# Output projection one slot earlier, and its row sums ahead of the older block's rounding

## The diff under test

The four quarters of the output projection of block i-1 stand behind projection slots 6 to 9 instead of 7 to 10. The mean and variance of its result are taken ahead of the rounding of block i-2 on VectorE instead of behind it. No instruction is added, and no wait is changed.

```diff
             if at:
                 kv(i, 0)
+            if wb:
+                wo(i - 1, 0)
             if pj:
                 proj(i + 1, 7)
             if at:
                 kv(i, 1)
             if wb:
-                wo(i - 1, 0)
+                wo(i - 1, 1)
...
             if pj and i >= 0:
                 proj(i + 1, 8)
             if wb:
-                wo(i - 1, 1)
+                wo(i - 1, 2)
             if pj:
                 t.wait_ge(v_qr, i + 2)
                 transp("q", i + 1, QR[:])
                 if i >= 0:
                     proj(i + 1, 9)
             if wb:
-                wo(i - 1, 2)
+                wo(i - 1, 3)
             if ln:
                 t.wait_ge(a_ln1, i + 3)
                 transp("ln", i + 2, LNB[:])
             if pj and i >= 0:
                 proj(i + 1, 10)
-            if wb:
-                wo(i - 1, 3)
...
+            if wb:
+                b = i - 1
+                q = 17 * (b % 2)
+                v.wait_ge(t_wo, b + 1)
+                if b >= 2:
+                    v.wait_ge(a_ln2, b - 1)
+                v.bn_stats(SA2[:, q:q + 6], bank(5))
+                v.bn_stats(SA2[:, q + 6:q + 12], bank(6))
+                v.drain()
+                v.bn_aggr(SA2[:, q + 12:q + 14], SA2[:, q:q + 12]).then_inc(v_l2, 1)
             if has(i - 2):
                 b = i - 2
...
                 v.tensor_scalar(XQ[:], XS[:], MAGIC, ST3[:, q + 18:q + 19],
                                 op0=ALU.subtract, op1=ALU.mult).then_inc(v_xq, 1)
-            if wb:
-                b = i - 1
...
-                v.bn_aggr(SA2[:, q + 12:q + 14], SA2[:, q:q + 12]).then_inc(v_l2, 1)
             prep(i, 3)
```

## What the kernel has to compute

```python
def attn(x):                            # x: layernorm of the input, per token
    q, k = rope(x @ Wq, x @ Wk); v = x @ Wv; g = x @ Wg
    o = chunked_retention(q, k, v)      # masked scores in a chunk, state S between chunks
    o = o * rsqrt(mean(o * o) + 1e-5) * g_norm_w
    return (o * silu(g)) @ Wo           # Wo: [2048, 1024]
x = x + layernorm(attn(layernorm(x)))
x = x + layernorm(ffn(layernorm(x)))    # ffn rounds its input to 8 bits per token:
# act_quant(x): s = 127 / max|x|;  round(x * s) / s
```

## Where the time went without the edit

| | before |
|---|---|
| median of 3 runs | 2235.04 us |
| profiled execution, its own time | 2237.17 us |
| its span on the slowest core | 2235.6 us |
| spans of the 8 cores | 2217.7 to 2235.6 us |
| TensorE matmul busy | 2033.7 us (91%) |
| VectorE busy | 1662.3 us (74%) |
| ScalarE busy | 1306.8 us (58%) |
| GpSimd busy | 445.8 us (20%) |

### One profiled run, no edit

How to read it: one execution, slowest core, us unless ns; L and a number is a source line. 1 busy time by engine, 2 the same in 40 slices (tenths; PEclk the granted TensorE clock), 3 DMA queues, 4 the chain that set the end, 5 groups by cost and what they waited for, 6 DMA issues and landing times. The chain is left out here.

```text
span 2235.6 us, 37827 instructions; the slowest of 8 cores (2217.7 to 2235.6 us)
## 1 busy us (share of the span) xinstructions
PE 2033.7 (91%) x11906; PEld 1039.7 (47%) x11906; DVE 1662.3 (74%) x2409; ACT 1306.8 (58%) x1887; POOL 445.8 (20%) x592
## 2 busy tenths in 40 slices
PE   1899999999899999999983489899999999999997
PEld 0455555444455555555541344345454545454554
DVE  1367767787888888888874387678777878787774
ACT  0467776767666665666651475655555556665540
POOL 1123323232332333323322000000000000000102
PEclk8899999999999999999996699999999999999998
DMA  9955665656564453453444201111222221111123
GB/s 176 178 129 157 161 188 153 201 163 202 161 185 131 137 147 119 135 156 121 131 134 164 93 15 32 28 32 46 47 47 47 48 48 48 43 39 38 41 55 75
DMA packets 88050, 237.61 MB, mean 106 GB/s; under 512 B 9371, under 2 KB 17947, under 8 KB 87599
## 3 DMA queue, kind: packets, MB, share of 16 engines
q1 hardware_dynamic: 70303, 184.86, 25.9%
q0 software_dynamic: 17552, 50.34, 13.7%
HBM read 201.60 MB, written 50.34 MB: 113 GB/s over the span
## 5 line engine op out<-in xcount | busy, mean ns | idle before, releaser
L425 PE MATMUL PS<-WBIG,XT 128*128 128x512 bf16 x3072 | 732.1, 384 | 30.9 <-DMA WBIG<-wv 27.0
L1097 PE MATMUL PS<-XQF,WBIG 128*128 128x512 bf16 (+2 forms) x2304 | 493.0, 358 | 13.9 <-DVE A L1247 13.2
L1114 PE MATMUL PS<-WBIG 128*128 128x512 fp8e4 (+2 forms) x2112 | 495.4, 379 | 5.6 <-DVE WBIG L1253 5.5
L425 PEld LDWEIGHTS PS<-WBIG,XT 128*128 128x128 bf16 x3072 | 291.6, 99 | 333.6 <-issue 47.2
L1223 DVE SCALAR_TENSOR_TENSOR A<-PS,CWB,A 128x510 f32<-128x510 f32 (+2 forms) x288 | 198.0, 688 | 191.4 <-ACT A L1156 191.0
L1097 PEld LDWEIGHTS PS<-XQF,WBIG 128*128 128x128 fp8e4 x2304 | 222.8, 98 | 243.2 <-issue 30.7
L1114 PEld LDWEIGHTS PS<-WBIG 128*128 128x128 bf16 (+2 forms) x2112 | 224.0, 107 | 234.4 <-issue 12.8
L1156 ACT ACTIVATE A<-PS,CWB 128x510 f32<-128x510 f32 (+2 forms) x288 | 209.7, 728 | 209.9 <-PE PS L1097 209.8
L511 PE MATMUL PS<-WBIG,OGT 128*128 128x512 bf16 x1024 | 243.0, 381 | 7.5 <-ACT OGT L637 6.8
L1247 DVE SCALAR_TENSOR_TENSOR A<-PS,CWB,A 128x510 f32<-128x510 f32 (+2 forms) x288 | 198.5, 689 | 17.7 <-DVE A L1223 0.5
L1168 ACT ACTIVATE WBIG<-A 128x510 bf16<-128x510 f32 (+2 forms) x288 | 166.0, 576 | 37.6 <-DVE A L1247 36.3
(11 more groups left out here) (119 smaller groups left out, 2641.4 us busy)
## 6 DMA issues: line engine op xcount, KB each, us to landing
WST<-w1t SPq DMA_DIRECT2D x64, 512.0 KB, 5.7
WST<-w2t SPq DMA_DIRECT2D x64, 512.0 KB, 5.1
XL<-x SPq DMA_DIRECT2D x32, 512.0 KB, 6.7
XS<-x POOLq DMA_DIRECT2D x32, 512.0 KB, 7.6
x1s<-XS SPq DMA_DIRECT2D x32, 512.0 KB, 3.2
FFO<-x1s POOLq DMA_DIRECT2D x24, 512.0 KB, 5.5
y<-FFO SPq DMA_DIRECT2D x24, 512.0 KB, 2.6
CTB<-cq SPq DMA_DIRECT2D x32, 256.0 KB, 2.8
```

Of the source, the lines that this page charges most:

```text
L425: mm = t.matmul(bank(n % 3), XT[:, (b % 2) * D + c * 128: (b % 2) * D + (c + 1) * 128], W[:, c * wm + off:c * wm + off + 512], start=(c == ...
L1097: mm = t.matmul(hbank(st)[:, 0:n2], W1F[:, c * 4096 + k * 128: c * 4096 + (k + 1) * 128], xqf(w, c, 0, n2), start=(c == 0), stop=(c == 7))
L1114: mm = t.matmul(obank(o)[0:m, hf * 512:(hf + 1) * 512], ych(w, c, 128 * j, 128 * j + m), W2F[:, c * 1024 + hf * 512: c * 1024 + (hf + 1) * ...
```

## Timing with the edit

The kernel now needs 0.73% less time.

The changed kernel took 2218.31 us (median of 4 runs, 2216.94 to 2222.09) against 2234.76 us for the kernel before in the same comparison: a ratio of 0.9927, 95% interval 0.991 to 0.9944, or 16.4 us less.

A forecast was written before the change was run, and what follows sets the result against it. TensorE was taken as the bound in the attention stage's steady turns, idle while waiting for ScalarE's normalisation; about 9, about 3 and 2 us, together 14 us off 2235.04, gave 2221 us, 8 times in 10 between 2210 and 2235.

The forecast's parts named there:

- The freed banks: Attention stage: sums moved ahead by 3.33 us, ScalarE's pass up to about 1.8 us earlier, shortening TensorE's 16.2 us wait.
- Both halves together: Last quarter ends near 816.4, too late for sums at 815.05; quarters moved earlier end near 814.3, so VectorE need not wait.
- The last turns: End of attention stage: about 3 of the longest wait's 4.9 us saved, plus an estimated 2 us from the tail.
- an earlier tail: After the last turns: an earlier pass starts the chain of residual addition and normalisation sooner, an estimated 2 us.
- the ordinary waits: TensorE's waits for ScalarE's normalising pass, without the longest: about 9 of 11.3 us saved.
- The feared loss: TensorE stalls at the first quarter, rounding slips: some 0.5 us in each of 30 turns, about 2250 us; slower: chance 0.08.
- two small margins: 0.8 us on TensorE before the first quarter, 0.7 us on VectorE between the last quarter's end and the sums.

The follow-up runs named there:

- the slots alone: Against the kernel before: the projection's quarters behind slots 6 to 9, the sums still behind the rounding; 2251.18 us, ratio 1.007.

## Review

### Why the prediction was right, and where its reasons fell short

The forecast was 2221 us, 14 us less; 2218.3 us was measured. The main cause of the outcome is one half of the change, the sums of the projection's result standing ahead of the rounding of the older block on VectorE: with that alone the kernel took 2217.4 us, ratio 0.9923 (0.9907 to 0.9939), against 0.9927 for the whole change. It works through ScalarE's normalising pass, which frees the two banks of TensorE's outputs and comes earlier, and the time falls in three places: turns 17 to 30 of the attention stage, its last turns, and turns 9 to 16.

**The freed banks: right.** It was argued that TensorE's outputs wait for the pass that empties the two banks they share with the older block, and that earlier sums take most of that wait away. "Up to about 1.8 us" earlier was forecast for the pass; counted from the transpose of the keys, which comes once a turn, it started 5.9 to 6.0 us behind on average in turns 17 to 30 and no longer 7.5 to 7.8 us. The wait, 12.0 to 18.1 us on each core, disappeared on all of them. In turns 17 to 30, where it was TensorE's only wait of weight, it was 7.0 us on the median core before (9.0 us on the slowest), and the median core gained 6.4 us: nearly every turn now takes 33.4 to 33.6 us, where before two in three took 34.2 us or more. A turn of the kernel before with this wait, on VectorE, GpSimd, ScalarE and TensorE (start, length, engine, line; in brackets the idle time before it and what ended it):

```profile
957.86 0.21 DVE L925 BATCH_NORM_AGGREGATE SM<-SM 128x2 f32<-128x12 f32 x1
958.03 0.75 DVE L810 TENSOR_SCALAR WT<-WST,WSC 128x1024 fp8e4<-128x1024 f32 x1
958.23 0.63 POOL L404 TENSOR_SCALAR SM<-SM 128x1 f32<-128x1 f32 x1 [12.42 <-DVE SM L925]
958.89 1.28 DVE L813 SCALAR_TENSOR_TENSOR WT<-WST,WSC,WT 128x1024 fp8e4<-128x1024 f32 x1
959.01 1.59 POOL L407 TENSOR_TENSOR SM<-SM,NEGH 128x1 f32<-128x1 f32 x1
...
960.78 0.26 POOL L410 TENSOR_SCALAR SM<-SM 128x1 f32<-128x1 f32 x1 [0.18 <-POOL SM L407]
961.19 1.21 ACT L663 ACTIVATE XS<-PS,SM 128x1024 f32<-128x1024 f32 x1 [1.87 <-POOL SM L410]
962.29 0.59 ACT L603 ACTIVATE QKS<-PS 128x512 f32<-128x512 f32 x1
962.54 0.22 PE L464 MATMUL PS<-VT,ABM 128*128 128x128 bf16 x1 [0.59 <-ACT XS L663]
...
963.11 0.69 DVE L777 TENSOR_TENSOR RP<-QKS,CTB 128x512 bf16<-128x512 f32 x1 [1.73 <-ACT QKS L603]
```

The late pass holds up two engines here: TensorE for 0.59 us, and VectorE for 1.73 us, because the copy of the query projection (L603) stands behind the pass in ScalarE's stream. VectorE, late already, is made later, and by the order of its stream so are its next sums; that this loop adds to the loss was not isolated. In these turns that second wait fell from 18.2 us (slowest core before) to 0.8 us (slowest core after). The prediction named only the first of the two.

**Both halves together: not needed.** It was said that the last quarter of the output projection ends too late for the moved sums, and so its four quarters were put one slot ahead as well. With the sums moved alone VectorE waited 32.5 us in all for the last quarter, the pass started as early as with both, and the time was the same, 2217.4 us. With the quarters moved alone the kernel was slower, 2251.2 us: the second half of the state update then stands behind the first quarter, VectorE waits up to 0.7 us for it in a turn, and TensorE's wait for the pass in turns 17 to 30 grew from 7.0 to 12.0 us on the median core. The step from the first wait to the second was read from the rows; with both halves moved VectorE has the first wait too (7.9 us in those turns) and loses nothing by it.

In the whole change the earlier quarters bring nothing that can be measured, and turns 1 to 8, where nothing waited for the pass, take 2.7 us more. The prediction had no such cost. They are 3.5 us longer with the quarters moved alone, and 1.6 us with the sums moved alone, where three of the eight cores stayed at the old 268.9 us. Part of it shows as a wait: on every core of the kernels with earlier quarters, and on none of the others, TensorE waits 1.4 to 1.7 us in these turns for ScalarE to copy one transpose out before it may write the next, because the last quarter no longer stands between the two. How the rest divides stays open.

**The last turns: near in size, another mechanism.** About 3 us were put down for a shorter wait of TensorE for the pass (4.9 us), and 2 us for an earlier tail; 6.7 us were gained. The first of the two terms failed: the 4.9 us gave way, on every core, to 4.2 or 4.3 us at the same place, in which TensorE waits for VectorE's mask (`PE PS L464 <- DVE ABM L769` in the waits after), so that some 0.6 us was won there. What counts most is the order of two transfers. Before, on the slowest core:

```profile
PE PS L496 <- DVE OT L894: 18.6, 1, 18.6
```

```profile
1165.92 0.33 SPq L295 DMA_DIRECT2D WBIG<-wq  x1
...
1167.65 0.96 POOL L351 DMA_DIRECT2D XS<-x  x1 [1.90 <-ACT XS L663]
...
1184.19 0.69 DVE L855 BATCH_NORM_STATS2 SM<-XS 128x6 f32<-128x512 f32 x1 [13.35 <-DMA XS<-x]
```

The earlier pass lets the residual's transfer (XS<-x) be issued 1.2 us ahead of the 4 MB weight load (WBIG<-wq) and no longer 1.7 us behind it. From issue to use it then takes 7.6 us and not 16.5 us. VectorE, which waits for it, comes sooner to the outputs that TensorE transposes next, and that wait of TensorE fell from 18.6 to 12.5 us. With the old order put back in turns 30 to 32 alone the kernel took 2227.3 us, the transfer stood behind the load again and took 16.8 us. With the pass left early and only the transfer held back behind the load, the last turns took 94.2 us, against 87.7 us with the change and 94.4 us before. The Trainium skill says in "DMA: Bandwidth & Descriptors", section "Issuing engines are not separate DMA queues", that transfers started by the scalar, sync or GpSimd engine run on the same 16 DMA engines and interleave. The trace agrees: one was issued from GpSimd and the other from SyncE, and the later one took more than twice as long.

**Turns 9 to 16: hardly in the sum.** They gained 6.7 us, known to some 3.5 us, by which two kernels with the same code there differ. Most of TensorE's wait there was not for the banks (1.6 to 4.3 us on the eight cores before) but for ScalarE's copies of transposes (12 to 19 us), and ScalarE waited 24 to 35 us for weights to be staged. With the residual's transfer held back to 11.3 to 12.6 us behind the keys' transpose, against 8.8 to 9.7 us in the changed kernel and 10.4 to 11.0 us before, these turns lost all of it (292.1 us against 283.7 us), although TensorE's wait for the pass stayed away. So a late transfer costs time there. How much of the 6.7 us is the earlier transfer's and how much the pass's own stays open, since that run put the transfer later than it had ever been.

So the main mechanism was right, and that the total came so close is in part luck, as missing terms set each other off. For the ordinary waits 9 us were put down, and turns 9 to 30 gave 13.1 us (6.7 and 6.4); for the last turns 5 us, and they gave 6.7 us; the first turns took 2.7 us back. The medians of the stages add up to 17.1 us in place of 14.

The feared loss, that two small margins fail in most turns, did not come. The 0.8 us between ScalarE's last squares, which must have read the outputs out of the banks, and the first quarter of the projection held, with 1.3 us of waiting in 2 places in all, and VectorE waited as long for the last quarter after as before (9.7 us on the slowest cores).

### What to carry to other kernels

When an engine's in-order stream holds a short step that other engines wait for behind a longer one that nobody needs soon, swap the two, and try that swap alone before anything that is meant to support it. A step that frees a buffer should also be looked at for what it lets start: here the last turns, where it brought a transfer ahead of a long one, gained as much (6.7 us) as the turns where only the freed buffer counted (6.4 us). Before two changes go in together, measure each alone; here one was the whole gain and the other had a cost of its own.

### What the runs showed of the hardware

A power of 128x1 elements on GpSimd took 1.59 us beside VectorE's rounding of weights (above, L407 beside L813) and 0.57 us beside a reduction, in the changed kernel's turn:

```profile
943.41 0.21 DVE L906 BATCH_NORM_AGGREGATE SM<-SM 128x2 f32<-128x12 f32 x1
943.54 1.20 DVE L911 TENSOR_REDUCE SM<-XS 128x1 f32<-128x1024 f32 x1
943.78 0.23 POOL L404 TENSOR_SCALAR SM<-SM 128x1 f32<-128x1 f32 x1 [9.09 <-DVE SM L906]
944.16 0.57 POOL L407 TENSOR_TENSOR SM<-SM,NEGH 128x1 f32<-128x1 f32 x1
...
944.90 0.26 POOL L410 TENSOR_SCALAR SM<-SM 128x1 f32<-128x1 f32 x1 [0.18 <-POOL SM L407]
```

From the first to the last of the three GpSimd steps it is 2.81 us in the one turn (958.23 to 961.04) and 1.38 us in the other, so the swap shortened the chain behind the sums by 1.4 us besides moving it. Over all 32 turns that power took 1232 ns on average before (slowest core, as in what follows), 1272 ns with the slots alone, 570 ns with the sums alone and 568 ns after: it follows the order on VectorE. In the kernel before, the first seven of these powers and the last one, in turns without the rounding of weights on VectorE behind the sums, took 0.57 us as well. The Trainium skill says in "SBUF — State Buffer", section "Who interferes with whom", that VectorE and GpSimd share a pair of ports, that a VectorE instruction with two inputs in SBUF contends there with a GpSimd instruction that reads SBUF, and that a tensor reduction never contends on this chip. The trace agrees: the slow power ran beside such an instruction (L813 reads WST and WT), the fast one beside a reduction. What this shortening alone is worth was not tried.
